# Earlier bias parts, a reordered load queue and later statistics at the start of an AdaLN / mixture-of-experts kernel

## The chip, the cores and the metric

One core of one Trainium2 chip runs the whole kernel. The metric is the device time in microseconds of one execution. The engines are named as in the profile: PE is the tensor engine (PEld its weight loads), DVE the vector engine, ACT the scalar engine, POOL GpSimd, SP the sync engine, which only issues DMA transfers. A name with q behind it (SPq, ACTq) is the issuing of a DMA on that engine's queue.

## The reference

Sixteen batches of 256 tokens with 128 channels go through one layer. A condition vector per batch gives six modulation rows; the first two (shift `sa`, scale `ca`) modulate the normalised input.

```python
mod = (_silu(L0_c) @ L0_wmod).reshape(L0_c.shape[0], 6, 1, -1)
sa, ca, ga, sb, cb, gb = (mod[:, 0], ..., mod[:, 5])
ga = (2 * (ga >= 0) - 1) * jnp.maximum(jnp.abs(ga), 0.25)      # gb likewise
h = _layernorm(x) * (1 + ca) + sa
x = x + ga * attention_and_moe(h, ...)   # linear attention in chunks of 64, then 8 experts, top 2
h = _layernorm(x) * (1 + cb) + sb
x = x + gb * ffn(h, w1, b1, w2, b2)
```

Inside the attention, `h` is RMS-normalised and projected to keys, values and gates with `Wk, Wv, Wg` and the biases `bk, bv, bg`, and to queries with `Wq`; the output goes through `Wo` with the bias `bo`.

## The kernel before

Each engine has its own hand-written program, and semaphores tie them together. Nothing is scheduled by a tool: an engine works its list strictly in order, and a wait holds everything that stands behind it on that engine, the DMA issues too.

The 4096 tokens are 32 tiles of 128 tokens; a batch is two tiles. The kernel has a setup, an attention phase of 22 steps (`STEPS`), the eight experts, and the feed-forward network in eleven groups. In the attention phase, step `s` takes batch `s` in (its modulated input `h`), finishes the projections and the state of batch `s - 1`, and the output of batch `s - 2`. This document numbers batches from 0: `h(0)`, `h(1)`, `h(2)` are the tiles `h` of the first three.

The setup and the first steps are what the change touches:

- The input `x` comes in five pieces (`PIECES`): 2, 6, 8, 8 and 8 tiles. For each, DVE makes statistics (`norm_stats`, line 713, and `norm_moments`, lines 719 to 727), POOL raises the variance to the power -0.5 (`norm_scale`, line 468, giving `rstd`), and DVE makes `nmr` from it (`norm_bias`, line 733). ACT then writes the normalised tile `xhat` (line 575).
- The modulation: `tanh` of the condition on ACT, `silu` on DVE (lines 737 to 740), a transpose on PE, `siluT` (line 742). PE spreads the first two batches' shift and scale rows over all partitions itself (line 1150, needs only `wmod[:, 0:2C]`), DVE copies them into `rows` (lines 759, 760). The full product for all batches (lines 1154, 1155) needs the rest of `wmod`; DVE then runs `modulation()` (lines 765 to 777) on it, SP stores the result to DRAM as `mod_rows` (line 365), and from batch 2 on SP loads each batch's two rows back, spread over the partitions (`load_rows`, line 346).
- `h` is `xhat * rows + rows` on DVE (lines 859 and 869). ACT squares it (line 611), POOL makes `r1` (line 502), ACT scales it to `hn` (line 643), PE transposes it (line 1189), ACT copies it to `hnT` (line 584).
- The biases enter the projections through a small matmul (`spread_bias`, line 1165) of ones against `bias3`, three bf16 parts whose sum is the f32 bias. DVE splits `bias` into the parts (lines 745 to 749), ACT stores them to DRAM (`bias_rows`, line 559) and later loads them back in another shape (line 580). Both of these stand in ACT's own list: the load is behind `xhat` of batch 0 and ahead of the squares of `h(0)`.
- SP's list of loads (lines 348 to 362) is issued in one run: condition, identity, two tiles of `x`, `wmod` columns, six tiles of `x`, `wkvg`, the rest of `wmod`, `wq`, the big constants, more of `x`, `wo`, `wr`, the rest of `x`, `empty`. Then comes the store of `mod_rows` and the wait for it. In the steps SP issues `empty_slots` (line 380, 330 KB each, three in step 1, three in step 2, two in step 3), which clears the experts' slots in DRAM, and `load_rows(s, j)` for the step's own batch, so that `rows` of batch 2 stand behind three of these stores.

After step 3 the first projections of each batch (`kab` line 895, `ka` line 898, `kphi` line 922, the numerator line 1239, `o` line 915) form a ring over PE, ACT and DVE that repeats in every step.

Of the kernel before, what the change touches and what calls it, by code (L numbers as in the profile page):

```python
# [10 lines left out]
ALU = mybir.AluOpType  # L11
# [86 lines left out]
def adaln_moe(nc, x_d, c_d, wmod_d, wkvg_d, wq_d, wo_d, wr_d, w1_d, w2_d, f1_d, f2_d,  # L98
# [8 lines left out]
    with ExitStack() as ctx:  # L107
# [34 lines left out]
        bias = sb("bias", [BROWS, 3, B_ALL // BROWS])  # L142
# [190 lines left out]
        def live(key, lag):  # L333

            return key == IN_LOOP or 0 <= key - lag < BATCH
# [3 lines left out]
        def _(sp):  # L339
            def load_x(i):  # L340
                a, b = PIECES[i].start, PIECES[i].stop
                sp.dma_start(x[:, a:b, :], x_d[a * P:b * P, :].rearrange("(t p) c -> p t c", p=P)).then_inc(ld_x[i], 16)
# [8 lines left out]
            sp.dma_start(wmod[:, 0:2 * C], wmod_d[:, 0:2 * C]).then_inc(ld_cols, 16)  # L351
            load_x(1)
            sp.dma_start(wkvg[:, :], wkvg_d).then_inc(ld_kvg, 16)
            sp.dma_start(wmod[:, 2 * C:6 * C], wmod_d[:, 2 * C:6 * C]).then_inc(ld_wmod, 16)
            sp.dma_start(wq[:, :], wq_d).then_inc(ld_q, 16)
            sp.dma_start(konst[:, K_TRI:K_ALL], const_d[:, K_TRI:K_ALL]).then_inc(ld_const, 16)
            load_x(2)
# [30 lines left out]
            def step(s, half, j, key):  # L388
                if live(key, 0) and key not in (0, 1):
                    load_rows(s, j)  # L390
                if key == 1:
# [160 lines left out]
        def _(act):  # L552
# [14 lines left out]
            def step(s, half, j, key):  # L567
# [3 lines left out]
                if live(key, 0):  # L571
# [5 lines left out]
                    ins.then_inc(xhat_ok, 1)  # L577
                if key == 0:
                    act.wait_ge(st_bias, 16)
                    act.dma_start(bias3[:, :], bias3_d).then_inc(ld_bias, 16)  # L580
                if live(key, 1):
# [127 lines left out]
        def _(dve):  # L709
# [20 lines left out]
            def norm_bias(i):  # L730
# [3 lines left out]
                                         op0=ALU.mult, op1=ALU.mult).then_inc(nmr_ok, 1)  # L734

            dve.wait_ge(tanh_c, 1)
            dve.scalar_tensor_tensor(out=silu[:, :], in0=cond_t[:, :], scalar=1.0, in1=cond[:, :],
# [4 lines left out]
            dve.tensor_copy(siluT[:, :], ps[:, 7, 0:BATCH]).then_inc(siluT_ok, 1)  # L742
            dve.wait_ge(ld_bias, 16)
            for i in range(2):
                dve.tensor_copy(bpart[:, i, :], bias[:, i, :]).then_inc(bias_step, 1)
                dve.wait_ge(bias_step, 2 * i + 1)
                dve.tensor_tensor(bias[:, i + 1, :], bias[:, i, :], bpart[:, i, :], ALU.subtract).then_inc(bias_step, 1)
                dve.wait_ge(bias_step, 2 * i + 2)
            dve.tensor_copy(bpart[:, 2, :], bias[:, 2, :]).then_inc(bias_ok, 1)
            dve.wait_ge(ld_x[0], 16)  # L750
            norm_stats((0, 1))
            norm_moments(0)
            dve.wait_ge(ld_x[1], 16)
            norm_stats(range(2, 8))
            norm_bias(0)
# [6 lines left out]
            def modulation():  # L762
# [9 lines left out]
                dve.scalar_tensor_tensor(out=mod_m[:, :, :], in0=g, scalar=-1.0, in1=g, op0=ALU.mult, op1=ALU.max).then_inc(mod_step, 1)  # L772
                dve.wait_ge(mod_step, 6)
                dve.tensor_scalar(mod_s[:, :, :], mod_s[:, :, :], 1.0, None, ALU.subtract).then_inc(mod_step, 1)
                dve.tensor_scalar(mod_m[:, :, :], mod_m[:, :, :], 0.25, None, ALU.max).then_inc(mod_step, 1)
# [72 lines left out]
            def step(s, half, j, key):  # L848
# [22 lines left out]
                if s - 4 in ENDS:  # L871
                    route_place(ENDS[s - 4])
                    route_slots(ENDS[s - 4])
                if key == 0:
                    norm_moments(1)
                    modulation()
                    norm_bias(1)
                    dve.wait_ge(ld_const, 16)
                    dve.wait_ge(ld_vec, 16)
# [577 lines left out]
```

## Time and profile before

| | us |
|---|---|
| median of 3 runs | 332.83 (332.47 to 333.76) |
| the profiled execution | 332.04 |
| its span in the trace | 330.0 |
| around the span (332.04 - 330.0) | 2.0 |
| `h(0)` complete | 10.0 |
| `h(2)` starts | 25.1 |
| attention phase ends, experts begin | about 166 |

Times inside the trace are counted from the start of the span. PE is busy 279.1 us (85%), DVE 229.7 us (70%), ACT 174.0 us (53%) and POOL 155.2 us (47%). These shares are averages over stages. The change lies in the first 25 us, where no engine is busy all the time, so what counts there is which wait ends last.

### The profile page before, as it was taken

To read this page: it belongs to the slowest core of one execution; us is meant where nothing else is said; L and a number is where in the kernel's file an instruction comes from. 1 tells how busy PE (TensorE), PEld (TensorE's weight loads), DVE (VectorE), ACT (ScalarE), POOL (GpSimd) and SP (SyncE) were. 2 spreads that over 40 slices of the span, in tenths; PEclk is the share of its full clock that TensorE was granted. 3 is DMA by queue.
4 is the path that set the end of the run, shared out by engine and by line. 5 is a ranking of instruction groups with operands and counts; after the bars stand their busy time and mean duration, and the time that the engine had idled before them with its cause. 6 is when DMAs were issued, how large, how long until landed. Compare 5 with 4: busy or idle time off the path is not lost.

```text
span 330.0 us, 5978 instructions
## 1 busy us (share of the span) xinstructions
PE 279.1 (85%) x1705; PEld 206.7 (63%) x1705; DVE 229.7 (70%) x839; ACT 174.0 (53%) x521; POOL 155.2 (47%) x166
## 2 busy tenths in 40 slices
PE   2499999898999999963029999999999798999994
PEld 1066666566666666642017888888879576677684
DVE  4679999999998989754034456556775899754543
ACT  2457777677778777523005343443330567666551
POOL 3220117775778585857710145665575534431000
PEclk9999999999999999985558999999999999999999
DMA  6969955333334311101142044443203342321112
GB/s 191 302 168 216 267 143 189 110 118 113 116 128 130 138 61 34 43 34 51 49 146 63 19 138 145 146 133 116 85 24 110 118 145 89 118 67 32 32 35 64
DMA packets 41815, 36.52 MB, mean 111 GB/s; under 512 B 3699, under 2 KB 37383, under 8 KB 41783
## 3 DMA queue, kind: packets, MB, share of 16 engines
q1 hardware_dynamic: 33936, 27.47, 29.0%
q0 software_dynamic: 3328, 6.54, 5.9%
q10 hardware_dynamic: 4518, 2.13, 2.2%
q8 instruction: 14, 0.23, 0.3%
q14 instruction: 19, 0.15, 0.1%
HBM read 20.55 MB, written 15.99 MB: 111 GB/s over the span
## 4 chain that ended last, share of the span: by engine, by line
PE 53%; DVE 21%; issue 10%; DMA 6%; POOL 5%; ACT 3%; SPq 1%; DVEq 0%; POOLq 0%; ACTq 0%
PE ps L1323 11%; PE ps L1335 10%; PE ps L1394 8%; PE ps L1386 6%; PE ps L1171 3%; POOL slots L474 3%; DMA rows<-mod_rows 2%; PE ps L1301 2%; DVE gnum L907 2%; PE ps L1239 2%; DVE qab L929 2%; DVE topi L814 2%; PE ps L1165 1%; PE ps L1311 1%; DMA wmod<-in_wmod 1%
## 5 line engine op out<-in xcount | busy, mean ns | idle before, releaser
L474 POOL DMA_INDIRECT slots<-xa,row_u x64 | 65.3, 1020 | 38.3 <-DVE row_u L842 22.9
L538 POOL DMA_INDIRECT pairs<-ys,slot_tok x40 | 41.8, 1045 | 49.3 <-issue 30.5
L657 ACT ACTIVATE hid<-ps,bcol 128x384 f32<-128x384 f32 x64 | 30.3, 523 | 59.5 <-PE ps L1323 59.1
L1335 PEld LDWEIGHTS ps<-w,hid 128*128 128x128 f32 x320 | 39.7, 192 | 2.3 <-issue 1.0
L1323 PE MATMUL ps<-xeT,w 128*128 128x256 f32 (+1 forms) x128 | 40.8, 450 | 0.4 <-DVE xeT L984 0.4
L1335 PE MATMUL ps<-w,hid 128*128 128x128 f32 x320 | 40.0, 275 | 0.7 <-issue 0.7
L1394 PEld LDWEIGHTS ps<-f,hid 128*128 128x128 f32 x256 | 31.7, 191 | 8.4 <-ACT hid L690 5.0
L1386 PE MATMUL ps<-hT,f 128*128 128x256 f32 (+1 forms) x88 | 34.5, 486 | 2.8 <-ACT hT L676 2.5
L690 ACT ACTIVATE hid<-ps,vec 128x256 f32<-128x256 f32 (+1 forms) x44 | 24.6, 568 | 21.3 <-PE ps L1386 21.1
L1394 PE MATMUL ps<-f,hid 128*128 128x128 f32 x256 | 33.4, 277 | 1.0 <-ACT hid L690 0.9
L1323 PEld LDWEIGHTS ps<-xeT,w 128*128 128x128 f32 x128 | 23.4, 200 | 10.3 <-issue 1.9
L970 DVE TENSOR_SCALAR xs<-xs 128x128 f32<-128x128 f32 x40 | 8.6, 292 | 27.0 <-DMA xs<-slots 27.0
L1171 PE MATMUL ps<-wkvg,hnT 128*128 128x128 f32 (+1 forms) x128 | 26.6, 353 | 0.0
L529 POOL TENSOR_TENSOR rstd<-var,power 128x2 f32<-128x2 f32 (+1 forms) x11 | 9.7, 880 | 34.7 <-DVE var L1091 34.7
L502 POOL TENSOR_TENSOR r<-ms,power 128x2 f32<-128x2 f32 x16 | 12.0, 752 | 27.3 <-ACT junk L611 27.1
L1171 PEld LDWEIGHTS ps<-wkvg,hnT 128*128 128x128 f32 x128 | 18.9, 199 | 6.3 <-issue 5.4
L1311 PE MATMUL ps<-konst,xs 128*128 128x128 f32 x40 | 7.0, 305 | 15.9 <-DVE xs L970 15.8
L666 ACT ACTIVATE xh<-x,nmr,rstd 128x128 f32<-128x128 f32 x32 | 13.4, 484 | 12.7 <-DVE nmr L1101 12.6
L1109 DVE TENSOR_TENSOR y<-ps,b_rows 128x256 f32<-128x256 f32 (+1 forms) x11 | 6.0, 544 | 20.1 <-PE ps L1394 20.0
L1386 PEld LDWEIGHTS ps<-hT,f 128*128 128x128 f32 x88 | 13.8, 191 | 8.1 <-ACT hT L676 6.5
L1007 DVE TENSOR_TENSOR yb<-ps,b_rows 128x384 f32<-128x384 f32 (+1 forms) x16 | 7.8, 490 | 14.1 <-PE ps L1335 14.1
L1255 PE MATMUL ps<-hnT,wq 128*128 128x256 f32 x64 | 17.4, 397 | 0.0
(162 smaller groups left out, 608.7 us busy)
## 6 DMA issues: line engine op xcount, KB each, us to landing
w<-in_w SPq DMA_DIRECT2D x16, 256.0 KB, 4.3
pairs<-res SPq DMA_DIRECT2D x8, 512.0 KB, 4.1
slots<-empty SPq DMA_DIRECT2D x8, 330.0 KB, 7.3
xs<-slots SPq DMA_DIRECT2D x8, 330.0 KB, 3.9
ac<-pairs SPq DMA_DIRECT2D x5, 512.0 KB, 4.2
rows<-mod_rows SPq DMA_DIRECT2D x14, 128.0 KB, 3.4
x<-in_x SPq DMA_DIRECT2D x3, 512.0 KB, 7.5
ac<-pairs SPq DMA_DIRECT2D x6, 256.0 KB, 2.9
```

Source lines behind the costliest of these rows:

```text
L474: pool.indirect_dma_start(slot_d[:, :], bass.IndirectOffsetOnAxis(row_u[:, t, k:k + 1], 0), xa[:, t, :], None, bounds_check=SLOTS - 1, oob ...
L502: pool.tensor_tensor(r1[:, j % 2, :], ms1[:, j % 2, :], power[:, 0:TPB], ALU.pow).then_inc(r1_ok, 1)
L538: pool.indirect_dma_start(pair_d[:, :], bass.IndirectOffsetOnAxis(slot_tok[q][:, t:t + 1], 0), ys[q][:, t, :], None, bounds_check=TOPK * T ...
L657: act.activation(hid[:, q, k, a:b], ps[:, 2 + 2 * (k % 2) + i, 0:b - a], ACT.Gelu, bias=bcol[:, q, k:k + 1]).then_inc(gelu_ok, 1)
L666: ins = act.activation(xh2[:, t, :], x[:, first + t, :], ACT.Identity, bias=nmr2[:, q, t:t + 1], scale=rstd2[:, q, t:t + 1])
L690: act.activation(hid2[:, q, k, 0:n], ps[:, 2 + k % 2, 0:n], ACT.Gelu, bias=vec[:, V_FB1 + k:V_FB1 + k + 1]).then_inc(gelu2_ok, 1)
L1171: ins = pe.matmul(out[:, t, :], hnT[:, q, P * t:P * t + P], wkvg[:, cols], start=False, stop=(t == TPB - 1))
L1255: ins = pe.matmul(q_ps[:, cols], wq[:, C * i:C * i + C], hnT[:, q, :], start=True, stop=True)
L1323: pe.matmul(ps[:, 2 + 2 * (k % 2) + i, 0:b - a], w1[:, q, P * k:P * k + P], xeT[:, q, a:b], start=True, stop=True).then_inc(up_mm, 1)
L1335: ins = pe.matmul(ps[:, 6 + i, at:at + P], hid[:, q, k, P * t:P * t + P], w2[:, q, k, :], start=(k == 0), stop=(k == HB - 1))
L1386: pe.matmul(ps[:, 2 + k % 2, 0:n], f1[:, P * k:P * k + P], hT[:, q, 0:n], start=True, stop=True).then_inc(up2_mm, 1)
L1394: ins = pe.matmul(ps[:, 4 + q, P * t:P * t + P], hid2[:, q, k, P * t:P * t + P], f2[:, k, :], start=(k == 0), stop=(k == HB - 1))
```

## The change

Four things are moved.

1. DVE splits the bias first of all, ahead of `silu` and of `siluT`.
2. SP waits for the finished split (`bias_ok`) before it issues `wkvg`, so that ACT's store of the parts is issued about together with it. Behind `wq`, SP waits until that store has landed (`st_bias`), and issues the load of `bias3` itself, ahead of the big constants. ACT's wait and its load are gone.
3. On DVE the statistics of tiles 2 to 7 (and the wait for their `x`) go from between the moments and `nmr` of the first two tiles to behind `h(0)`; `norm_bias(1)` goes from behind `modulation()` to the middle of it.
4. SP loads the rows of batch `s + 1` in step `s` (from step 1 on), ahead of that step's other transfers; before, it loaded those of batch `s`. The wait in `load_rows` for batch `b` is the same as before, `h_ok >= b - 1`.

```diff
@@ SP
             load_x(1)
+            sp.wait_ge(bias_ok, 1)
             sp.dma_start(wkvg[:, :], wkvg_d).then_inc(ld_kvg, 16)
             sp.dma_start(wmod[:, 2 * C:6 * C], wmod_d[:, 2 * C:6 * C]).then_inc(ld_wmod, 16)
             sp.dma_start(wq[:, :], wq_d).then_inc(ld_q, 16)
+            sp.wait_ge(st_bias, 16)
+            sp.dma_start(bias3[:, :], bias3_d).then_inc(ld_bias, 16)
             sp.dma_start(konst[:, K_TRI:K_ALL], const_d[:, K_TRI:K_ALL]).then_inc(ld_const, 16)
...
-                if live(key, 0) and key not in (0, 1):
-                    load_rows(s, j)
+                if live(key + 1, 0) and key != 0:
+                    load_rows(s + 1, j + 1)
@@ ACT
-                if key == 0:
-                    act.wait_ge(st_bias, 16)
-                    act.dma_start(bias3[:, :], bias3_d).then_inc(ld_bias, 16)
@@ DVE
+            dve.wait_ge(ld_bias, 16)
+            for i in range(2):
+                ...
+            dve.tensor_copy(bpart[:, 2, :], bias[:, 2, :]).then_inc(bias_ok, 1)
             dve.wait_ge(tanh_c, 1)
...
-            dve.wait_ge(ld_bias, 16)
-            for i in range(2):
-                ...
-            dve.tensor_copy(bpart[:, 2, :], bias[:, 2, :]).then_inc(bias_ok, 1)
             dve.wait_ge(ld_x[0], 16)
             norm_stats((0, 1))
             norm_moments(0)
-            dve.wait_ge(ld_x[1], 16)
-            norm_stats(range(2, 8))
             norm_bias(0)
...
                 dve.wait_ge(mod_step, 6)
+                norm_bias(1)
                 dve.tensor_scalar(mod_s[:, :, :], mod_s[:, :, :], 1.0, None, ALU.subtract).then_inc(mod_step, 1)
...
                 if key == 0:
+                    dve.wait_ge(ld_x[1], 16)
+                    norm_stats(range(2, 8))
                     norm_moments(1)
                     modulation()
-                    norm_bias(1)
```

On DVE, from the first variance on (line 727 of tiles 0 and 1), this is how the list changes; `nmr` and `rows` are of batch 0, the `BN_STATS` x6 are tiles 2 to 7.

```order
 L727 SCALAR_TENSOR_TENSOR var<-dmean,var 128x2
+L733 SCALAR_TENSOR_TENSOR nmr<-mean,rstd 128x2
+L757 COPY rows<-ps 128x2x128
+L758 TENSOR_SCALAR rows<-ps 128x2x128
+L858 TENSOR_TENSOR h<-xhat,rows 128x256
+L868 TENSOR_TENSOR h<-h,rows 128x256
 L713 BN_STATS stat<-x 128x6 x6
-L733 SCALAR_TENSOR_TENSOR nmr<-mean,rstd 128x2
-L759 COPY rows<-ps 128x2x128
-L760 TENSOR_SCALAR rows<-ps 128x2x128
-L859 TENSOR_TENSOR h<-xhat,rows 128x256
-L869 TENSOR_TENSOR h<-h,rows 128x256
```

The six statistics stood ahead of everything that leads to `h(0)` and now stand behind it.

On SP, from the constants to the steps' first transfers, before; `bias` is loaded by ACT here.

```order
L356 DMA konst<-in_konst 128x1344
L342 DMA x<-in_x 128x8x128
L358 DMA wo<-in_wo 128x128
L359 DMA wr<-in_wr 128x8
L342 DMA x<-in_x 128x8x128 x2
L362 DMA empty<-in_empty 128x660
L365 DMA mod_rows<-mod 16x768
L380 DMA slots<-empty 128x5x132 x3
L346 DMA rows<-mod_rows 128x256
```

The same stretch of SP's list with the change:

```order
L358 DMA bias<-bias_rows 3x512
L359 DMA konst<-in_konst 128x1344
L342 DMA x<-in_x 128x8x128
L361 DMA wo<-in_wo 128x128
L362 DMA wr<-in_wr 128x8
L342 DMA x<-in_x 128x8x128 x2
L365 DMA empty<-in_empty 128x660
L368 DMA mod_rows<-mod 16x768
L346 DMA rows<-mod_rows 128x256
L383 DMA slots<-empty 128x5x132 x3
```

The bias load is now the first of the second part of the loads, and the rows of batch 2 changed places with three stores of `empty`. PE's list is the same in both kernels.

## Rows read from the trace of the kernel before

**Rows 1.** Chain that ended last, first 26 us: start, duration, what
```profile
3.68 4.54 DMA wmod<-in_wmod
...
14.00 3.26 DMA mod_rows<-mod
...
18.98 6.07 DMA rows<-mod_rows
```

**Rows 2.** Timeline, first 17 us: start, duration, engine, line, operation, count [idle before]
```profile
3.30 0.28 DVE L737 SCALAR_TENSOR_TENSOR silu<-cond_t,cond 16x128 f32<-16x128 f32 x1 [3.30 <-ACT cond_t L556]
...
4.36 0.16 DVE L745 CAST bpart<-bias 16x32 bf16<-16x32 f32 x1
...
5.18 0.17 DVE L749 CAST bpart<-bias 16x32 bf16<-16x32 f32 x1
...
6.70 0.70 POOL L468 TENSOR_TENSOR rstd<-var,power 128x2 f32<-128x2 f32 x1 [3.80 <-DVE var L727]
6.80 1.26 DVE L713 BATCH_NORM_STATS2 stat<-x 128x6 f32<-128x128 f32 x6 [0.18 <-DMA x<-in_x]
...
7.97 0.14 DVE L733 SCALAR_TENSOR_TENSOR nmr<-mean,rstd 128x2 f32<-128x2 f32 x1
...
8.15 0.88 ACT L575 ACTIVATE xhat<-x,nmr,rstd 128x128 f32<-128x128 f32 x2 [4.89 <-DVE nmr L733]
...
9.60 0.42 DVE L869 TENSOR_TENSOR h<-h,rows 128x256 f32<-128x256 f32 x1
...
11.04 0.68 DVE L765 COPY mod<-ps 16x512 f32<-16x512 f32 x1 [0.23 <-PE ps L1155]
...
11.98 0.31 ACT L611 ACTIVATE junk<-h 128x128 f32<-128x128 f32 x1 [2.95 <-DMA bias_rows<-bpart]
...
14.86 0.17 DVE L733 SCALAR_TENSOR_TENSOR nmr<-mean,rstd 128x6 f32<-128x6 f32 x1 [0.88 <-POOL rstd L468]
...
15.85 0.45 ACT L584 ACTIVATE hnT<-ps,vec 128x256 f32<-128x256 f32 x1
...
16.07 0.42 DVE L859 TENSOR_TENSOR h<-xhat,rows 128x256 f32<-128x256 f32 x1 [1.04 <-ACT xhat L575]
```

**Rows 3.** Timeline, 17 to 30 us, same columns
```profile
19.35 0.69 DVE L895 TENSOR_TENSOR kab<-ps,konst 128x512 f32<-128x512 f32 x1
...
24.98 1.58 PE L1171 MATMUL ps<-wkvg,hnT 128*128 128x128 f32 x8
...
25.07 0.42 DVE L859 TENSOR_TENSOR h<-xhat,rows 128x256 f32<-128x256 f32 x1 [1.07 <-DMA rows<-mod_rows]
...
27.51 0.18 DVE L904 TENSOR_SCALAR den<-ps 128x32 f32<-128x32 f32 x1
```

**Rows 4.** DMA issues of the first 30 us: what, queue, count, KB each, us to landing
```profile
x<-in_x SPq DMA_DIRECT2D x3, 512.0 KB, 7.5
...
vec<-in_vec ACTq DMA_DIRECT2D x1, 24.0 KB, 2.1
cond<-in_c SPq DMA_DIRECT2D x1, 8.0 KB, 1.5
...
bias_rows<-bpart ACTq DMA_DIRECT2D x1, 3.0 KB, 6.0
```

**Rows 5.** Windows: stretch and length, busy us by engine (instructions), granted clock, DMA share, GB/s
```profile
0.00:5.30 5.30, 0.64 (x2) 0.59 (x3) 1.39 (x9) 1.59 (x2) 2.36 (x13) 1.00 0.49 141
...
0.00:7.50 7.50, 2.30 (x5) 1.35 (x5) 3.31 (x21) 1.59 (x2) 3.06 (x14) 1.00 0.62 175
...
7.50:16.50 9.00, 3.49 (x7) 0.80 (x8) 6.27 (x26) 3.50 (x11) 2.08 (x2) 1.00 1.06 306
...
16.00:24.00 8.00, 7.46 (x23) 4.89 (x24) 6.81 (x28) 4.18 (x15) 2.33 (x2) 1.00 0.62 154
```

**Rows 6.** PE groups by form, 16 to 24 us: count | busy us, mean ns | idle
```profile
L1171 PE MATMUL ps<-wkvg,hnT 128*128 128x256 f32 x4 | 1.9, 634 | 0.0
```

**Rows 7.** The same view, 24 to 31 us
```profile
L1171 PE MATMUL ps<-wkvg,hnT 128*128 128x256 f32 x4 | 1.0, 380 | 0.0
```

More of the change, by code:

```diff
@@ L734, in norm_bias @@
                                          op0=ALU.mult, op1=ALU.mult).then_inc(nmr_ok, 1)
+            dve.wait_ge(ld_bias, 16)
+            for i in range(2):
+                dve.tensor_copy(bpart[:, i, :], bias[:, i, :]).then_inc(bias_step, 1)
+                dve.wait_ge(bias_step, 2 * i + 1)
+                dve.tensor_tensor(bias[:, i + 1, :], bias[:, i, :], bpart[:, i, :], ALU.subtract).then_inc(bias_step, 1)
+                dve.wait_ge(bias_step, 2 * i + 2)
+            dve.tensor_copy(bpart[:, 2, :], bias[:, 2, :]).then_inc(bias_ok, 1)
             dve.wait_ge(tanh_c, 1)
@@ L742, in _ @@
             dve.tensor_copy(siluT[:, :], ps[:, 7, 0:BATCH]).then_inc(siluT_ok, 1)
-            dve.wait_ge(ld_bias, 16)
-            for i in range(2):
[L745 to L748, printed above, removed]
-            dve.tensor_copy(bpart[:, 2, :], bias[:, 2, :]).then_inc(bias_ok, 1)
             dve.wait_ge(ld_x[0], 16)
```

## Prediction, made before the changed kernel ran

> **What bounds the kernel now.** I read the chain of waits first. In the first 26 us it goes from SP's loads to the rest of `wmod`, the modulation, its store, the empty stores and the rows of batch 2, which land at 18.98 + 6.07 = 25.05 [rows 1]; behind them it has work of DVE and PE alone, `den` at 27.51 being its first pass through the ring [rows 3]. So whatever the start gains reaches the end if the ring is entered earlier, and nothing but the start is touched. The timeline then shows a second chain in the same 25 us, almost as late: ACT has `xhat` of batch 0 ready at 9.03 and `h(0)` is complete at 10.02, but the squares start at 11.98 only, because ACT waits for the bias store [rows 2]. `hnT` of batch 0 ends at 16.30, `h(1)` starts at 16.07 behind an idle 1.04 [rows 2], `kab` at 19.35, and `h(2)` at 25.07 behind an idle 1.07 that ends with the rows [rows 3]. Taking away the rows' wait alone is therefore worth at most 1.07; more needs the second chain too. The change works on both.
>
> **Bias split first.** Five operations, from 4.36 to 5.35, 0.99 us [rows 2]. When `bias` (2 KB) lands is not shown; the condition took 1.5 us and `vec` 2.1 from their issues [rows 4], and `bias` is issued at the same time as the condition, 0.73. That gives 2.2 to 2.8; I take 2.3, by the condition, which has as many rows. The split ends at 3.3, just when `tanh` is done and `silu` starts, 3.30 [rows 2]. Cost about nothing; up to 0.5 if `bias` lands at 2.8, partly hidden by the wait for the `wmod` columns.
>
> **SP behind the split.** `wkvg` was issued at 3.09 and the rest of `wmod` at 3.68 [rows 1]; they go to about 3.35 and 3.95. Issued by then are 738 KB, which were moved only at 5.3 (5.3 us at 141 GB/s are 747 KB [rows 5]), so 2 us of transfers lie ahead and the DMA engines don't run dry. `wmod` should land at 8.2 as before, 8.5 at worst; PE's product then ends at 11.0 to 11.3.
>
> **The store and SP's second wait.** The store took 6.0 us when issued at 5.38 [rows 4]. Ahead of it lay about 1740 KB (2498 issued less 760 moved), which is 5.7 us at 306 GB/s [rows 5]: it landed about when what was issued before it had. Now it is issued at 3.35 with 2 us of transfers ahead, plus about one for completion: I take 3.2, landing at 6.6. Bounds: from below 1.5, by the condition; from above 6.0, by its own row. SP stands from 4.85 until then. Behind it wait the bias load, the constants, `x` from tile 8 on, `wo`, `wr`, `empty`. The 1314 KB issued by then have moved at 7.5 (175 GB/s [rows 5]), and the constants' first bytes move some 1.5 us after their issue at 7.1, at 8.7: a hole of 1.2 us in the transfers, and all later landings move by 1.2. What that costs: `x` of tiles 8 to 15 landed at 5.10 + 7.5 = 12.6 [rows 4] and is wanted at 15.0 (below), so the cover is 2.4 us. The constants are one place ahead and wanted at 14.1; 512 KB at 306 GB/s make that 1.7 us earlier, so they fit too. `bias3` lands near 10, wanted at 14.5. Cost zero; one for one beyond a hole of 2.4.
>
> The Trainium skill, page "DMA: Bandwidth & Descriptors", section "Queues, rings and completion order", says the engines take turns between the queues packet by packet, but that a semaphore increment lands only after every earlier write of that engine, across queues. By its first half the store would be quick, near 2 us, and the hole nearly gone; by the second it waits for its neighbours, as the 6.0 us agree. The sum is the same by either.
>
> **Statistics behind `h(0)`.** `nmr` of tiles 0 and 1 stood behind six statistics, 1.26 us, which began at 6.80; POOL's `rstd` was done at 7.40 but `nmr` came at 7.97 [rows 2]. With the bias split away as well, DVE gets to the first statistics at 4.55 instead of 5.27, bounded by `x` landing at 4.4 to 4.9. `nmr` comes near 7.1, the PE rows are there at 7.0, their two copies end at 7.85, `xhat` (0.88 [rows 2]) at 8.0, and `h(0)` at 8.9 instead of 10.02. Then the six statistics, 1.26, and the moments, 0.87 (9.94 to 10.81 before), end at 11.0: that is when PE's product is ready, and the cover is exactly used up. `modulation()` took 11.04 to 13.99 [rows 1, 2]; with `nmr` put in it ends at 14.1, so the store of `mod_rows` is 0.1 later.
>
> **ACT without its wait.** The squares start at 8.95 instead of 11.98. The same 0.70 (squares), 0.8 (`r1`), 0.7 (`hn`) put `hn` of batch 0 at 11.2 instead of 14.26. POOL's `rstd` of tiles 2 to 7, formerly held behind `r1` until 13.51, runs from 11.1 to 12.4, so DVE makes `nmr` at 13.0, in the modulation, not at 14.86 [rows 2]. `xhat` of batch 1 is done at 14.05, `hnT` of batch 0 at 14.5 (16.30 before), and DVE is free at 14.1: `h(1)` starts at 14.15 instead of 16.07, **1.9 earlier**. The stall on ACT was 2.95 us [rows 2], of which 1.9 come through; the modulation is late next.
>
> **Through step 1 and 2.** `h(1)`, eight statistics, moments and `kab` run back to back on DVE: `kab` goes from 19.35 [rows 3] to 17.45, and the chain behind it with it. DVE can start `h(2)` at 22.1. The rows: `mod_rows` lands 1.2 later than its 17.26 [rows 1], at 18.5, the load now goes first, and takes 3.3 (the last 3.3 of its 6.07; three empty stores of 330 KB ahead of it were the rest [rows 1]), so 21.8. The wait is gone. Next limit is PE: the projections of batch 1 ran 24.98 to 26.56 and the numerator behind them let DVE go on at 27.51 after 0.2 of slack [rows 3]. 1.9 earlier for PE, so `den` at 25.4: **2.1 earlier**, and the rows may be as late as 23.0 without loss. Batch 3's rows stand behind three empty stores as before and land near 28, wanted at 29.5. The other transfers go one batch later under the same triggers; nobody is close to waiting for them.
>
> **Sum.** 1.9 to 2.1; I take 2.0. The profiled execution had 332.04: 330.0. The median of the runs is 0.8 above it, 332.83, so the changed kernel's median is 330.8.
>
> **Rivals.**
> *Clock of the array later than its work.* The same form of projection took 634 ns for batch 0 and 380 for batch 1, though the granted clock reads 1.00, the level of 2.4 GHz, from 16 to 24 us [rows 5 to 7]; the step between lies near 22.8. If it does not move with the work, the state updates and the bias matmuls ahead of batch 1's projections run slow and PE is 0.8 late: gain 1.2, 331.6. For it: nothing in the first 20 us made the array quicker. Against: PE has less idle time before. The Trainium skill, "TensorE: Matmul & The Clock Gate", "Part 1", says an idle array starts at the lower clock and that the transition varies from run to run. The step in durations agrees, the printed clock does not.
> *SP held too long: slower.* The store is small, but SP now stands on its landing with 2606 KB behind. Up to a landing at 7.9 it is free; beyond, each us costs one. At 9.35 (the 6.0 us of before) the gain is 0.5, 332.3; at 9.9 it is gone; at 11.85 (8.5 us) the kernel is 1.9 slower, 334.8. For it: the 6.0 us. Against: less than a third of the bytes ahead.
> *More comes through.* If the array quickens earlier, values and gates of batch 0 come sooner, `h(2)` starts near 22.1 and its 2.9 pass: 329.9.
> *The start is no limit further on.* Some later transfer holds the ring: 332.8. The chain shows none.
>
> **How the numbers follow.** Forecast 330.8, its own range 330.2 to 331.4: 0.54. Clock 0.17; SP held 0.08 mildly and 0.07 to a loss; more comes through 0.10; no effect 0.04. A measurement of this kernel tells about 0.5% (1.66 us) from no change, so faster means under 331.2: most of the forecast's own case and the larger gain, 0.58. Slower is 0.07, the rest 0.35. The range runs from 329.7 to 332.6.
>
> **What would show it.** Right: no idle on ACT ahead of the first squares; these near 9; `h(1)` near 14.2, `kab` 17.5, `h(2)` near 22.2 with no idle that ends with the rows, first numerator 2 us earlier, all later steps of the same length; a hole of some 1.2 us in the transfers after 7.5. Wrong: the bias store landing after 8, DVE waiting for `x` or the constants, the modulation starting after 11.3, or PE's slow matmuls reaching into batch 1.

## The result and the profile after

| | before | changed |
|---|---|---|
| median of the runs, us | 332.84 (332.37 to 335.03, 6 runs) | 328.91 (328.29 to 331.63, 6 runs) |
| profiled execution, us | 332.04 | 328.85 |
| its span, us | 330.0 | 326.8 |

The ratio of changed to before is 0.9893, 95% interval 0.9866 to 0.992: faster, by 3.9 us between the medians. The forecast was 330.8, with a range from 329.7 to 332.6. The direction is right, the gain is about twice what was forecast, and the time lies below the range.

The timeline of the changed kernel, first 26 us (start, duration, engine, line, operation, count, idle before and what ended it), answers to [rows 2, 3]:

```profile
3.51 0.17 DVE L742 CAST bpart<-bias 16x32 bf16<-16x32 f32 x1
...
3.71 0.36 ACTq L562 DMA_DIRECT2D bias_rows<-bpart  x1
...
6.83 0.16 DVE L733 SCALAR_TENSOR_TENSOR nmr<-mean,rstd 128x2 f32<-128x2 f32 x1 [0.82 <-POOL rstd L471]
...
7.17 0.31 SPq L358 DMA_DIRECT2D bias<-bias_rows  x1
...
8.05 1.89 PE L1154 MATMUL ps<-wmod,siluT 128*16 128x512 f32 x2 [1.19 <-DMA wmod<-in_wmod]
8.47 0.42 DVE L868 TENSOR_TENSOR h<-h,rows 128x256 f32<-128x256 f32 x1
...
8.93 0.31 ACT L611 ACTIVATE junk<-h 128x128 f32<-128x128 f32 x1 [1.03 <-DVE h L868]
...
10.88 0.67 DVE L763 COPY mod<-ps 16x512 f32<-16x512 f32 x1
...
12.87 0.17 DVE L733 SCALAR_TENSOR_TENSOR nmr<-mean,rstd 128x6 f32<-128x6 f32 x1
...
13.85 0.45 ACT L584 ACTIVATE hnT<-ps,vec 128x256 f32<-128x256 f32 x1
14.08 0.42 DVE L858 TENSOR_TENSOR h<-xhat,rows 128x256 f32<-128x256 f32 x1 [0.21 <-ACT xhat L578]
...
17.36 0.68 DVE L895 TENSOR_TENSOR kab<-ps,konst 128x512 f32<-128x512 f32 x1
...
18.34 0.34 SPq L346 DMA_DIRECT2D rows<-mod_rows  x1
...
19.91 1.18 PE L1176 MATMUL ps<-vone,kphi 128*128 128x288 f32 x2
...
21.95 0.42 DVE L858 TENSOR_TENSOR h<-xhat,rows 128x256 f32<-128x256 f32 x1
...
23.01 1.58 PE L1171 MATMUL ps<-wkvg,hnT 128*128 128x128 f32 x8
...
25.27 0.19 DVE L904 TENSOR_SCALAR den<-ps 128x32 f32<-128x32 f32 x1 [0.36 <-PE ps L1239]
```

Two waits are gone and a third is shorter. ACT no longer stands 2.95 us for the bias store; its squares start at 8.93 with only the wait for `h` in front. DVE starts `h(1)` at 14.08 instead of 16.07, behind an idle 0.21 instead of 1.04, and `h(2)` at 21.95 with no idle that ends with the rows. `den` comes at 25.27 instead of 27.51, 2.24 earlier. The issue of the rows stands at 18.34, ahead of the empty stores.

The chain of waits, in order of time (start, duration, what), answers to [rows 1]:

```profile
0.73 1.87 DMA bias<-in_bias
2.62 0.23 DVE bpart L738
...
10.97 0.59 DVE mod L763
...
13.95 0.37 ACT hnT L584
...
15.24 2.87 PE ps L1171 x8
```

The three transfers that carried the chain of before, the rest of `wmod`, the modulation's store and the rows, are no longer in it; `bias` itself is the only transfer of the start that is. From 2.62 on the start is work of DVE, POOL, ACT and PE. DMA has 2% of the whole chain where it had 6%.

The DMA issues of the changed kernel between 3 and 5.5 us (what, queue, count, KB each, us to landing) answer to [rows 4]:

```profile
wmod<-in_wmod SPq DMA_DIRECT2D x1, 256.0 KB, 3.9
...
bias_rows<-bpart ACTq DMA_DIRECT2D x1, 3.0 KB, 3.5
```

And one window, 7.5 to 9 us (length; busy us of PE, weight loads, DVE, ACT and POOL with their instructions; granted clock; DMA share; GB/s), answers to [rows 5]:

```profile
7.50:9.00 1.50, 0.94 (x2) 0.24 (x3) 1.12 (x4) 0.47 (x3) 0.00 (x0) 1.00 0.54 120
```

This is the hole in the transfers behind SP's wait: 120 GB/s where 9 to 12 us has 340. In this trace nobody waits for what it delays.

### The profile page after: what moved, and what is told of

Same layout as the page of the kernel before. It is cut to its first block, busy times and chain, and to the rows that moved or that the text cites. A ratio compares the mean times of both kernels' runs of the same rounds, so it can differ in the third digit from the quotient of the medians.

```text
span 326.8 us, 5979 instructions
## 1 busy us (share of the span) xinstructions
PE 278.6 (85%) x1705; PEld 206.7 (63%) x1705; DVE 229.9 (70%) x839; ACT 174.2 (53%) x521; POOL 155.6 (48%) x166
## 3 DMA queue, kind: packets, MB, share of 16 engines
q1 hardware_dynamic: 33942, 27.47, 30.1%
## 4 chain that ended last, share of the span: by engine, by line
PE 56%; DVE 22%; issue 9%; POOL 6%; ACT 4%; DMA 2%; DVEq 0%; POOLq 0%; SPq 0%; ACTq 0%
PE ps L1323 11%; PE ps L1335 10%; PE ps L1394 8%; PE ps L1386 6%; PE ps L1171 5%; POOL slots L477 3%; PE ps L1239 2%; PE ps L1165 2%; PE ps L1301 2%; DVE gnum L907 2%; PE ps L1176 2%; DVE qab L929 2%; DVE topi L813 2%; PE ps L1311 1%; PE ps L1180 1%
## 5 line engine op out<-in xcount | busy, mean ns | idle before, releaser
L1165 PE MATMUL ps<-bias,ones 3*128 3x256 bf16 (+1 forms) x48 | 12.7, 317 | 6.0 <-DVE raw L800 3.4
```

The costliest lines, as they stand in the source:

```text
L1165: pe.matmul(out, ones3[:, 0:P], bias3[:, cols].unsqueeze(1).to_broadcast([3, TPB, cols.stop - cols.start]), start=True, stop=False)
```

## The experiments

Each run's ratio is to runs of the kernel before that were made together with it on the same chip. The times of `h(1)`, `h(2)` and the first `den` are from each kernel's one trace, in us; the medians are of all its runs.

| run | median (range, runs) | before beside it | ratio (95%) | h(1) | h(2) | den |
|---|---|---|---|---|---|---|
| same_before | 332.87 (332.27 to 333.23, 4) | 332.69 | 0.9991 (0.9956 to 1.0026) | 15.82 | 25.38 | 27.82 |
| third_before | 332.39 (331.21 to 333.23, 10) | 332.11 | 1.002 (0.9999 to 1.0041) | 15.38 | 24.63 | 27.07 |
| same_after | 329.44 (328.64 to 330.09, 4) | 332.69 | 0.9889 (0.9851 to 0.9926) | 14.10 | 21.94 | 25.20 |
| third_after | 329.33 (328.91 to 329.79, 4) | 332.11 | 0.9919 (0.9902 to 0.9935) | 14.07 | 22.09 | 25.42 |
| undo_rows_first | 334.62 (333.42 to 335.29, 4) | 332.69 | 1.0041 (1.0002 to 1.0081) | 14.30 | 26.28 | 29.07 |
| rows_first_alone | 331.39 (330.73 to 332.89, 4) | 332.69 | 0.9955 (0.9913 to 0.9996) | 16.61 | 24.45 | 27.47 |
| bias_alone | 334.32 (332.13 to 336.43, 10) | 333.09 | 1.0033 (0.9999 to 1.0066) | 14.89 | 26.50 | 29.28 |
| undo_statistics | 330.44 (330.29 to 331.26, 5) | 333.09 | 0.9903 (0.987 to 0.9936) | 14.88 | 22.64 | 25.66 |
| bias_load_one_later | 330.20 (329.54 to 330.73, 4) | 333.09 | 0.9886 (0.9843 to 0.9928) | 15.63 | 23.39 | 26.41 |
| hold_loads_only | 330.17 (329.21 to 330.62, 4) | 332.11 | 0.9935 (0.991 to 0.9959) | 14.54 | 22.30 | 25.32 |
| hnT_ahead_later_statistics | 329.91 (328.49 to 331.75, 4) | 333.09 | 0.9869 (0.982 to 0.9919) | 14.10 | 21.34 | 25.46 |
| keep_array_busy | 328.11 (325.99 to 328.88, 4) | 332.11 | 0.9861 (0.9819 to 0.9903) | 14.42 | 22.76 | 25.20 |
| before_one_more | 331.98 (331.29 to 333.85, 12) | 332.36 | 0.9997 (0.9973 to 1.0021) | 15.70 | 25.01 | 27.45 |
| after_one_more | 329.83 (328.26 to 330.38, 9) | 332.36 | 0.9913 (0.9881 to 0.9945) | 14.08 | 22.01 | 25.34 |

### Both kernels again

These are the kernels of both sides, unchanged.

> The kernel before, once more, for a second trace and the spread of its times. Both theories: ratio 1.000. Theory A (what came beyond the start, 1.0 us in the experts, is jitter of transfers' landings): from the first scaling of the experts' slots to the first up-projection of the last phase the traced time differs from the first trace's 88.9 us by some tenths, and can be as short as the changed kernel's 88.0. Theory B (the change made the later phase shorter): it stays at 88.9 +- 0.1. Start: h(2) at 25.1, first den at 27.5 in either.

> The changed kernel, once more. Start: h(2) at 21.95 and first den at 25.27, both within 0.1. Theory A: the same experts' stretch comes out anywhere between 87.7 and 89.2 us, and the ratio to the kernel before, on average, tends to what the start gives, 2.2 of 332.8 = 0.993. Theory B: 88.0 again, and a ratio of 0.989.

The changed kernel repeats its start closely; the kernel before does not. Its timeline in same_before:

```profile
25.38 0.43 DVE L859 TENSOR_TENSOR h<-xhat,rows 128x256 f32<-128x256 f32 x1 [1.51 <-DMA rows<-mod_rows]
...
27.82 0.18 DVE L904 TENSOR_SCALAR den<-ps 128x32 f32<-128x32 f32 x1
```

The wait for the rows is 1.51 here and was 1.07 in [rows 3]; `wmod` took 5.0 us from its issue where [rows 1] has 4.54. The kernel before has a start that depends on landings, so one profile of it is one sample. The stretch of the experts took 89.29 us here and 89.40 in same_after, as theory A allows and theory B does not.

Both were run once more later on, beside other kernels:

> The kernel before, a third trace. It tells whether the start of before wanders with the landing of its transfers (first den at 27.51 and 27.82 so far): theory, it lands anywhere from 27.2 to 28.5, since the bias store, wmod and the rows all end waits in it. The stretch from the first scaled slots to the last phase: 88.92 and 89.29 so far; 88 to 90 expected.

> The changed kernel, a third trace. Theory: its start does not wander, since DVE and PE set it: first den at 25.2 to 25.3 again (25.27 and 25.20 so far), h(2) at 21.95. The later stretch, 88.03 and 89.40 so far, again anywhere from 88 to 90. Rival (the change does shorten the later stretch): 88.2 or less. Ratio to before 0.989.

Over its three profiles, and a fourth with one idle instruction more (below), the kernel before has its first `den` between 27.07 and 27.82, mean 27.46; the changed one between 25.20 and 25.42, mean 25.31. The start gives 2.15 us, and the changed kernel's spread is a third of the other's, 0.22 us against 0.75.

### Undo the rows' new place

Taken from the changed kernel:

```diff
-                if live(key + 1, 0) and key != 0:
-                    load_rows(s + 1, j + 1)
+                if live(key, 0) and key not in (0, 1):
+                    load_rows(s, j)
```

> The changed kernel with the rows loaded as before, each batch's in its own step, so that the rows of batch 2 stand behind three empty stores again. My theory (the rows must be there by 23.0 for the gain of 2.2 to pass): the store of mod_rows lands at 18.3, the rows 7.8 later as in the kernel before, 26.1; h(2) starts at 26.1, one us later than in the kernel before, so a ratio of 1.003 and about 333.9 us: the other three parts alone are worth less than nothing. Rival (the rows' wait is one that other waits hide, as its idle of 1.07 in the kernel before suggests): at least half of the gain stays, 330.5 or less.

```profile
26.28 0.42 DVE L858 TENSOR_TENSOR h<-xhat,rows 128x256 f32<-128x256 f32 x1 [4.05 <-DMA rows<-mod_rows]
```

The timeline shows what was expected: `h(1)` is early, at 14.30, and all of it is lost on the rows, 4.05 us of idle. The kernel is slower than the kernel before by 0.4% (interval from 0.0 to 0.8%) and 5.2 us slower than same_after beside it. Without this edit the rest of the change does harm.

### The rows' new place alone

The same two lines the other way round, put into the kernel before.

> The kernel before with the rows' load moved ahead of the empty stores, and nothing else. My theory: mod_rows lands at 17.26, the rows at 20.5, h(2) starts when DVE is free, 24.03 instead of 25.07, but the projections of batch 1 stay at 24.98 and den moves from 27.51 to 27.25 only: gain 0.2 to 0.3, ratio 0.999. Rival (the chain's 6.07 us of transfer are the bound, and all of the 1.07 idle passes): 331.8, ratio 0.997.

The wait for the rows is gone (`h(2)` at 24.45 without idle), and the second chain of [rows 2] sets the start instead:

```profile
12.60 0.31 ACT L611 ACTIVATE junk<-h 128x128 f32<-128x128 f32 x1 [3.85 <-DMA bias_rows<-bpart]
```

This trace happened to have a late bias store, so its `den`, 27.47, says little. The median is 1.3 us under that of the kernel before, more than I had expected. The interval, 0.04 to 0.9%, still holds both the 0.1% of my theory and the 0.3% of the rival, so this run does not choose between them.

### Bias parts and SP's two waits alone

The kernel before with the split first, both waits and the `bias3` load on SP; rows and statistics as they were. Its core:

```diff
+            sp.wait_ge(bias_ok, 1)
             sp.dma_start(wkvg[:, :], wkvg_d).then_inc(ld_kvg, 16)
...
+            sp.wait_ge(st_bias, 16)
+            sp.dma_start(bias3[:, :], bias3_d).then_inc(ld_bias, 16)
```

> The kernel before with the bias parts alone moved (split first, SP waiting for it and loading bias3): no statistics moved, rows loaded as before. My theory: ACT's wait is gone, but nmr of tiles 2 to 7 still stands behind the modulation, 14.0, so h(1) starts near 15.1 instead of 16.07 and kab near 18.4; mod_rows lands at 18.3 and the rows 7.8 behind it, h(2) at 26.1 to 26.3, first den 28.9: 1.0 to 1.3 slower than before, ratio 1.004. Rival (ACT's wait was the larger part of the gain by itself): 331.5 or less.

```profile
26.50 0.42 DVE L859 TENSOR_TENSOR h<-xhat,rows 128x256 f32<-128x256 f32 x1 [3.68 <-DMA rows<-mod_rows]
...
29.28 0.19 DVE L904 TENSOR_SCALAR den<-ps 128x32 f32<-128x32 f32 x1 [0.27 <-PE ps L1239]
```

As expected: `h(1)` is 1.2 earlier than in [rows 2] and the rows' wait takes that and more: `den` ends up 1.8 later than in [rows 3]. The two halves of the change need each other: the rows' place alone gives 0.4%, the bias parts alone cost 0.3% (interval from 0.0 to 0.7%), together with the statistics they give 1.1%.

### Undo the statistics

The changed kernel with the statistics of tiles 2 to 7 ahead of `nmr` of tiles 0 and 1 again, and `norm_bias(1)` behind the modulation.

> The changed kernel with the statistics and nmr of tiles 2 to 7 back where they stood before. My theory: h(0) near 9.1, h(1) near 15.1 instead of 14.08, kab 18.4, projections of batch 1 near 24.0, first den 26.3: 1.0 later than the changed kernel, 330.2, ratio to before 0.992. Rival (the order of the statistics is hidden behind the modulation anyway): same start as the changed kernel, den at 25.25, 329.2.

PE's first update of the state, in its timeline:

```profile
20.71 0.75 PE L1176 MATMUL ps<-vone,kphi 128*128 128x288 f32 x2 [0.65 <-DVE kphi L922]
```

`h(1)` is 0.8 later than in the changed kernel, 14.88, and `kab` is too, 18.16 against 17.36, but `den` is only 0.4 later, 25.66, where I had expected 1.0. The line shows where it is caught up: PE's first update of the state takes 0.75 us here and 1.18 in the changed kernel, though its list is the same. The array became quick earlier beside its work in this trace; in the changed kernel's four traces the same two matmuls took 1.09 to 1.33 us. So 0.43 of the difference is hidden by the array, and this third part is worth 0.4 to 0.8 us of the start. The ratios, 0.9903 without it and 0.9889 for same_after, are no further apart than their intervals.

### Let SP go on before the store has landed

```diff
+            sp.dma_start(konst[:, K_TRI:K_ALL], const_d[:, K_TRI:K_ALL]).then_inc(ld_const, 16)
             sp.wait_ge(st_bias, 16)
             sp.dma_start(bias3[:, :], bias3_d).then_inc(ld_bias, 16)
-            sp.dma_start(konst[:, K_TRI:K_ALL], const_d[:, K_TRI:K_ALL]).then_inc(ld_const, 16)
```

The 672 KB of constants go out ahead of the wait, so that no hole opens.

> The changed kernel with SP issuing the big constants before it waits for the bias store, instead of after. My theory (the hole in the transfers costs nothing, since DVE and PE set the start): mod_rows lands 0.5 to 1.0 earlier than 18.3, h(2) stays at 21.9 to 22.0, den at 25.2, time as the changed kernel, 329.0 +- 0.6. Rival (what came beyond the start in the changed kernel has to do with when the early transfers end): the time moves by 0.7 or more though the first den does not.

My theory, that the start stays as it is, does not hold. The timeline of this kernel:

```profile
5.03 0.43 SPq L357 DMA_DIRECT2D konst<-in_konst  x1
...
9.69 1.89 PE L1154 MATMUL ps<-wmod,siluT 128*16 128x512 f32 x2 [2.83 <-DMA wmod<-in_wmod]
...
15.63 0.42 DVE L858 TENSOR_TENSOR h<-xhat,rows 128x256 f32<-128x256 f32 x1 [0.20 <-ACT xhat L578]
...
26.41 0.19 DVE L904 TENSOR_SCALAR den<-ps 128x32 f32<-128x32 f32 x1 [0.37 <-PE ps L1239]
```

and its DMA issues, 3 to 5.5 us, the columns as above:

```profile
konst<-in_konst SPq DMA_DIRECT2D x1, 672.0 KB, 6.7
...
wmod<-in_wmod SPq DMA_DIRECT2D x1, 256.0 KB, 5.6
...
bias_rows<-bpart ACTq DMA_DIRECT2D x1, 3.0 KB, 3.7
```

`wmod` was issued before the constants and still lands 1.7 later than in the changed kernel, 5.6 against 3.9 us. PE's product starts at 9.69 instead of 8.05, `h(1)` and `kab` are 1.5 and `den` is 1.1 later; the state update took 0.75 us in this trace too, and that hides 0.4. The wait on SP is therefore no mere cost that the hole's cover pays for: **it keeps the constants out of the way of `wmod`**, which PE and the modulation need first. How much that is worth, this one trace overstates. The kernel before issues the constants at the same distance behind `wmod`, and over the five traces in which nothing is held (its own three, rows_first_alone and before_one_more) `wmod` took 4.4 to 5.1 us. In the ten traces that hold the constants it took 3.7 to 4.3, so the mean gain of holding is about 0.8 us. In the whole kernel it isn't seen: the ratio, 0.9886 (same_after: 0.9889), has an interval of 0.4% either way, 1.4 us, and can't tell 1.1 us from nothing.

### Only hold the loads back

This follows from the last run: if holding is what helps, the kernel before should need little else. It gets the rows' new place and one wait; the split, the statistics and ACT's own load stay where they were.

```diff
             sp.dma_start(wq[:, :], wq_d).then_inc(ld_q, 16)
+            sp.wait_ge(st_bias, 16)
             sp.dma_start(konst[:, K_TRI:K_ALL], const_d[:, K_TRI:K_ALL]).then_inc(ld_const, 16)
```

> The kernel before with the rows' load moved ahead of the empty stores, and one wait more: SP waits for the bias store before it issues the big constants. The bias is split where it was, and ACT still loads bias3. New theory (what the change takes off the start is a queue of transfers: with the constants and x held back, the store and the rest of wmod have 550 KB ahead of them, not 1740): the bias store lands near 8.0 instead of 11.4, the rest of wmod at 8.0 or earlier instead of 8.2 to 8.8, ACT no longer waits, h(1) starts near 14.9, the first den near 25.7, as with the statistics undone; 330.5, ratio 0.992. Rival (the early split and the sync engine's load are what counts): the start stays that of rows_first_alone, den at 27.0 or later, 331.4 or more.

Its timeline:

```profile
8.25 0.33 SPq L357 DMA_DIRECT2D konst<-in_konst  x1
8.25 0.49 ACTq L581 DMA_DIRECT2D bias<-bias_rows  x1
...
9.78 0.31 ACT L612 ACTIVATE junk<-h 128x128 f32<-128x128 f32 x1 [1.03 <-DVE h L870]
...
14.54 0.42 DVE L860 TENSOR_TENSOR h<-xhat,rows 128x256 f32<-128x256 f32 x1 [1.04 <-ACT xhat L576]
...
20.38 0.75 PE L1177 MATMUL ps<-vone,kphi 128*128 128x288 f32 x2 [0.31 <-DVE kphi L923]
...
25.32 0.19 DVE L905 TENSOR_SCALAR den<-ps 128x32 f32<-128x32 f32 x1 [0.37 <-PE ps L1240]
```

The store is issued at 5.38 as before and took 2.9 us instead of 6.0; ACT's long wait is gone though its load still stands ahead of the squares. `den` is at 25.32, as early as in the changed kernel, but again with help from the array: `h(1)` and `kab` are 0.46 later than in the changed kernel (14.54 and 17.82), and the state update took 0.75 instead of 1.18. By my estimate from these lines, one wait and the rows' new place give 1.7 of the 2.15 us (2.15 less 0.46), and the array the rest in this trace. The median, 330.17, keeps 1.9 of the 2.8 us by which third_after is below the same runs of before; the intervals of the two ratios overlap (0.991 to 0.9959 and 0.9902 to 0.9935), so the 0.8 between them isn't clear of noise.

### A faster start still, and the array's clock

`hnT(0)` was made behind `xhat(1)` on ACT. This kernel makes it ahead, so the first projections can start earlier, and moves the statistics of tiles 8 to 15 from ahead of `kab` to ahead of `kphi` (four of them) and behind the first state (the rest):

```diff
+                if key == 1:
+                    act.wait_ge(hn_tr, s)
+                    act.activation(hnT[:, 1 - q, :], hnT_ps, ACT.Copy, scale=vec[:, V_S1:V_S1 + 1]).then_inc(hnT_ok, 1)
                 if key in (1, 4, 8, 12):
...
-                if key == 1:
-                    dve.wait_ge(ld_x[2], 16)
-                    norm_stats(range(8, 16))
-                    norm_moments(2)
```

> The changed kernel with two more moves: ACT copies hnT of batch 0 ahead of the normalised tile of batch 1 (it waited behind it from 11.9 to 13.85), and DVE makes the statistics of tiles 8 to 15 in the gap ahead of kphi (four) and behind the first state (four and the moments) instead of ahead of kab. My theory: PE starts the first projections at 12.5 instead of 14.45, kab at 14.9 instead of 17.4, kphi near 17.3 instead of 19.4; the rows of batch 2, landing near 21.4, become the last to arrive, h(2) at 21.5, first den near 24.0: 1.2 less than the changed kernel, 327.8, ratio 0.985. Rival (the slow matmuls of the start do not get quicker earlier and PE holds batch 1's projections at 22.9): den at 25.2, 329.0.

The timeline of PE:

```profile
12.74 1.58 PE L1176 MATMUL ps<-wkvg,hnT 128*128 128x128 f32 x8
...
21.59 2.93 PE L1176 MATMUL ps<-wkvg,hnT 128*128 128x128 f32 x8
```

and its windows (length, PE busy, granted clock, DMA share, GB/s):

```profile
12.00:16.00 4.00, 2.85 (x14) 1.00 1.21 292
16.00:20.00 4.00, 2.63 (x9) 0.77 0.42 133
20.00:24.00 4.00, 4.00 (x12) 0.50 1.12 260
```

The first projections start 2.4 earlier than in the changed kernel and run quick, 1.58 us. Then PE idles, the granted clock goes to 0.77 and to 0.50, the level of 1.2 GHz, and the second projections take 2.93 us. The gain is lost on that: `den` at 25.46 instead of the 24.0 that I had expected. The rival had the time about right (25.2) but not the cause: it had the matmuls slow all along, and here they were quick from the first projections on and slow again behind the idle time.

So the same kernel with five matmuls of `wkvg` with itself, whose result nobody reads, put ahead of the first state update to fill that idle time:

```diff
+                if key == 0:
+                    pe.wait_ge(mod_ok, 1)
+                    for _ in range(5):
+                        pe.matmul(ps[:, 6, 0:256], wkvg[:, 0:P], wkvg[:, 0:256], start=True, stop=True)
```

> The kernel with hnT of batch 0 ahead and later statistics, plus five matmuls whose result nobody reads, between PE's query projection of batch 0 (ends 15.2) and its first state update (17.4), to fill the idle 2.2 us after which all its matmuls ran slow until 24.5. They take 5 x 0.38 = 1.9 us in that gap. Theory (the idle stretch costs the array its faster clock, and that cost was the whole gain of the two moves): the projections of batch 1 take 1.58 us instead of 2.93 and start near 20.3 instead of 20.84, the first den moves from 25.46 to 23.8, set by the rows of batch 2 at 21.3; 1.5 us less than the changed kernel in the start, about 327.8, ratio to before 0.985. Rival (the slow stretch comes at its own time, whatever the array does): den stays at 25.2 to 25.5.

```profile
13.24 2.93 PE L1176 MATMUL ps<-wkvg,hnT 128*128 128x128 f32 x8
...
15.96 1.53 PE L1260 MATMUL ps<-hnT,wq 128*128 128x256 f32 x4
...
17.33 2.32 PE L1290 MATMUL ps<-wkvg 128*128 128x256 f32 x10
...
22.05 1.58 PE L1176 MATMUL ps<-wkvg,hnT 128*128 128x128 f32 x8
```

The second projections are quick, and the granted clock is 1.00 in all three windows. But the first ones, which stand ahead of the added matmuls in PE's list, now took 2.93, and `den` is at 25.20, not near 23.8. Slow first and quick later is also what every kernel without the added matmuls shows, other than hnT_ahead_later_statistics. The query projections at 15.96 took 1.53 us, between the 1.91 of the changed kernel and the 1.13 of later steps, so the array became quick ahead of the added matmuls, which begin at 17.33. Whether they kept it quick, or this trace just had its slow stretch elsewhere, one trace of each kernel can't tell: the theory is not shown. It has the lowest median of all kernels run, 328.11, 1.2 us under third_after, which ran beside it; the two ranges just don't overlap (up to 328.88, from 328.91), with four runs each.

The printed clock can't settle it, as the same windows of the changed kernel's first and third trace show (length; busy us by engine; granted clock; DMA share; GB/s):

```profile
16.00:20.00 4.00, 3.90 (x11) 2.64 (x10) 2.94 (x14) 1.86 (x7) 2.10 (x2) 1.00 0.40 128
16.00:20.00 4.00, 3.90 (x11) 2.64 (x10) 2.93 (x14) 1.87 (x7) 2.10 (x2) 0.50 0.35 120
```

The first line is of the profiled run, the second of third_after. PE is busy for the same 3.90 us with the same eleven matmuls, the first projections take 2.93 us in both, and one trace reads 1.00 and the other 0.50, the level of 1.2 GHz. So a reading of 1.00 this early doesn't exclude the lower level; the mean time of one form of matmul is the safer sign.

### Is the rest of the gain a matter of the place in DVE's program?

In the profiled pair the last step of the ring, from one `den` to the next, takes 7.40 us in the changed kernel and 7.71 before. One instruction more at the head of DVE's program, a memset of an early buffer, moves everything behind it by one place. It goes into both kernels:

```diff
         def _(dve):
+            dve.memset(early[:, :], 0.0)
             def norm_stats(tiles):
```

> The kernel before with one more vector-engine instruction at its very start, a write of one column that nothing waits for (0.1 us while the engine is idle). Theory (the vector engine's place in its instruction stream makes the idle of 0.2 us in the ring's last step): that interval becomes 7.40 instead of 7.71, and the time stays as before, ratio 1.000 +- 0.002, since POOL's scatters set the end of that phase; first den anywhere from 27.0 to 27.9. Rival 1 (the place in the stream also shortens the experts): stretch of 88.0 instead of 88.7 to 89.3 and ratio 0.997. Rival 2 (neither has to do with the stream): 7.71 and ratio 1.000.

> The changed kernel with the same extra instruction. Start as in the changed kernel, first den 25.2 to 25.4. Theory: the last interval may show 7.40 or 7.71, and the ratio to before stays 0.989 to 0.992. Rival 1: it returns to 7.71, with 89 in the experts' stretch and a ratio of 0.993, what the start alone gives.

DVE in the kernel before, in the last step of the ring, and under it the kernel with the memset:

```profile
143.89 0.43 DVE L889 SCALAR_TENSOR_TENSOR qphi<-qexp,qrel 128x256 f32<-128x256 f32 x1 [0.22 <-issue]
```

```profile
143.50 0.42 DVE L890 SCALAR_TENSOR_TENSOR qphi<-qexp,qrel 128x256 f32<-128x256 f32 x1
```

The idle 0.22 is not in the one trace with the memset, and the step falls to 7.41. The ratio, 0.9997, has an interval of 0.24% either way, 0.8 us, and can't tell 0.3 us from nothing; the traces can. From the first `den` to the experts' first scaled slots (`xs`) it is 142.99 us with the memset and 143.00 to 143.27 in the three traces of the kernel before, which have the idle; in the changed kernel's, which have none, it is 142.90 to 143.11. The 0.3 us are real in the ring, but at most 0.2 of them reach the experts in the mean. So they don't explain the larger gain.

## Why the prediction was right and wrong

**Bias split first: right.** `bias` landed at 2.60 (forecast 2.3), the split ended at 3.68 (3.3). `silu` moved from 3.30 to 3.60 and cost nothing: PE waits 1.19 us for `wmod` anyway.

**SP behind the split: right in time, wrong in kind.** `wkvg` was issued at 3.70 and `wmod` landed at about 8.05 (8.2). I put the step at "as before, 8.5 at worst". The landing of before is not fixed at 8.2, though: `wmod` takes 4.4 to 5.0 us from its issue there, from trace to trace, and 3.7 to 4.0 in the changed kernel.

**The store and SP's second wait: right on the landing and the hole, wrong on the price.** The store took 3.5 us (3.2), landing at 7.17 (6.6); the hole is there and nothing waited behind it. "Cost zero; one for one beyond a hole of 2.4" missed that holding the constants gives something: `wmod` is about 0.8 us quicker in the mean of the traces that hold them. The rival "SP held too long: slower" did not come: in every trace in which SP holds the constants the store took 2.9 to 3.9 us. The Trainium skill, "DMA: Bandwidth & Descriptors", "Queues, rings and completion order", says that a semaphore increment lands only after every earlier write of that engine, across queues. The traces agree: the store took 6.0 us with some 1,740 KB ahead of it, and 3.5 and 2.9 in the changed kernel and in hold_loads_only, where some 400 to 600 KB lay ahead (issued less moved, as in the prediction). In bias_load_one_later the constants come behind the store and it still takes 3.7: what lies ahead counts.

**Statistics behind `h(0)`: right.** Forecast and measured: `nmr` 7.1 and 6.83, end of `h(0)` 8.9 and 8.89, start of the modulation 11.04 and 10.88. It is worth 0.4 to 0.8 us of the start.

**ACT without its wait: right.** Squares 8.95 and 8.93, `nmr` of tiles 2 to 7 at 13.0 and 12.87, end of `hnT(0)` 14.5 and 14.30, `h(1)` 14.15 and 14.08.

**Through step 1 and 2: right.** `kab` 17.45 and 17.36, the rows' issue 18.5 and 18.34, their landing 21.8 and 21.2, `h(2)` 22.1 and 21.95, projections of batch 1 at 23.1 and 23.01, `den` 25.4 and 25.27. The rival on the clock did not come in this trace: the state update took 1.18 us at 19.91 where it took 1.16 at 21.90 before, so the step from slow to quick matmuls, which comes at its end, is about 2 us earlier, as the work is. That is luck as much as rule. The state update took 0.75 us in undo_statistics, bias_load_one_later, hold_loads_only and in the memset kernel of before, so the step isn't tied to the work; it can come early too and is worth 0.43 us then.

**Sum: wrong.** This is the step that failed. The forecast took the start's gain as the whole gain: "whatever the start gains reaches the end", and "nothing but the start is touched". What lies behind the start was put at nothing, and 2.0 us was the sum. In the profiled pair the start gave 2.24, and the pair differs by 3.19; the medians differ by 3.9. In the three later comparisons of the changed kernel with runs of the kernel before beside it (same_after, third_after and, with the memset, after_one_more) it is 3.3, 2.8 and 2.5, so the first comparison is a high one. Over all its runs the kernel before has 332.58 (74 runs) and the changed one 329.09 (14 runs), 3.5 us; with the memset kernels counted in it is 3.1 (86 and 23 runs). What the runs show in the step's place:

- *The start.* Its gain is 2.15 by the mean of four traces a side. The trace of before was a middling one (27.51 against a mean of 27.46), so this term was sized about right.
- *What lies behind it.* The stretch of the experts, some 89 us, differs from run to run of one kernel: 87.99 to 89.40 in four traces of the changed one, 88.71 to 89.29 in four of the kernel before, means 88.68 and 88.95. The timeline of before shows why: DVE waits there for the slots of each expert.

```profile
194.53 1.07 DVE L970 TENSOR_SCALAR xs<-xs 128x128 f32<-128x128 f32 x5 [3.08 <-DMA xs<-slots]
```

  That wait is between 1.6 and 3.6 us, expert by expert, over the traces of both kernels. In the profiled pair this stretch gave 0.89 of the 3.19; in the other three pairs -0.1, 0.7 and -0.4. The larger gain of the profiled pair is luck to that extent.
- *The offset between trace and median.* The forecast put 0.8 on top of 330.0, the distance of the profiled run of before from its median. That only turns the sum into the median of before less 2.0, and it is no mistake of the mechanism. But the median came from three runs and was 0.25 above that of 74, and the same offset is 0.06 on the changed kernel. Without it the sum would give 330.0, nearer by luck and still 1.1 above the median.

Spans of the four traces a side differ by 2.6 us (330.05 and 327.43). Of the 2.6, 2.15 lie in the start, 0.3 in the experts' stretch and 0.2 in the rest. The remaining 0.5 to 0.9 up to the difference of all medians has no place in any trace that I have, and its cause stays open. It isn't the mean granted clock of the array, which is 0.948 in 68 runs of before and 0.950 in the changed kernel's 14. One lead is left untested. Of the 23 runs of the changed kernel, with and without the memset, the four with a mean clock of 0.958 are the four fastest, 328.26 to 328.47; without them the median is 329.79, 0.35 higher. Of 80 such runs of before whose clock is on record two read that high, and none of the traced runs does. In these the array may have become quick earlier in the start, which PE's part of the new chain would let through; no trace shows it.

**The range** failed for the same reason: its lower end, 329.7, was 330.8 less 1.1 and had only the start in it. It had no term for anything behind the start, for a landing that moves from run to run, or for a median of three runs. I had given the larger gain 0.10, with 329.9.

## What to carry to other kernels

Before costing a wait in a load queue at zero, ask which earlier load it protects: loads issued later share the engines and put off those that were issued first, here by about 0.8 us in the mean. Where a chain runs through landings, profile the kernel more than once, sum from the mean, and give what lies behind the changed stretch a range of its own instead of nothing. Before reading an experiment's gain off one late instruction, compare the same matmuls' times in both traces: here 0.43 us came from the array and not from the edit. And take the two late chains of one place together: each half of this change alone was worth 0.4% or cost 0.3%.

## What the runs showed of the hardware

- A 256 KB load issued ahead of 672 KB took 5.6 us in one trace and 4.4 to 5.1 in five others, and 3.7 to 4.3 in the ten where the 672 KB were held back: the order of issue in one queue did not keep the later load from slowing the earlier one.
- A store of 3 KB took 5.4 to 6.7 us in the kernels that issue it at 5.4 us with all loads ahead, and 2.9 to 3.9 us where it comes early or SP holds the constants.
- The same eight projections took 1.58 or 2.93 us. In hnT_ahead_later_statistics (0.50, after PE had idled) and in third_after (0.50 from 16 to 20 us) the granted clock shows it; in the profiled run of the changed kernel, with the same 2.93 us at 15.17, it reads 1.00 throughout.
- When the array becomes quick in the start is not tied to the work: the first state update took 0.75 to 1.33 us over the kernels and traces, with the same list on PE.
- An idle 0.22 us on DVE, at 143.89 us in the kernel before, was in its three traces and not in the one with one more instruction placed 140 us earlier.
